# The copy of the kept scan state moves from ScalarE to VectorE, behind VectorE's half of the next b

**Profile.** One profiled execution on the slowest core, in us unless ns is written; L12 is line 12 of the kernel. 1 busy time (PEld: TensorE's weight loads), 2 busy tenths in 40 slices (PEclk: granted clock), 3 DMA queues, 4 the chain that ended last, 5 costly groups with the idle time before them and its releaser, 6 DMA issues.

```text
span 1254.1 us, 18744 instructions
## 1 busy us (share of the span) xinstructions
PE 1098.0 (88%) x5712; PEld 713.8 (57%) x5712; DVE 1025.5 (82%) x1284; ACT 642.4 (51%) x1150; POOL 1019.7 (81%) x627
## 2 busy tenths in 40 slices
PE   4878888889877978898789998789898999999998
PEld 2445645566555546466655565545675565667654
DVE  2626977998698979979996888987987788979985
ACT  3365536565566346464474547563546545546431
POOL 4044978889899979878899988888889987989873
PEclk9989999989998999999999999999989999999999
DMA  7316565655656674665557576547555777776584
GB/s 270 124 53 227 187 193 169 191 176 163 217 177 219 199 261 155 202 210 180 166 172 251 198 252 209 171 146 264 175 146 181 223 253 246 227 243 212 188 253 154
DMA packets 131683, 247.66 MB, mean 197 GB/s; under 512 B 15456, under 2 KB 15584, under 8 KB 130560
## 3 DMA queue, kind: packets, MB, share of 16 engines
q1 hardware_dynamic: 131584, 246.47, 61.0%
HBM read 238.28 MB, written 8.13 MB: 196 GB/s over the span
## 4 chain that ended last, share of the span: by engine, by line
PE 30%; DVE 16%; issue 10%; ACT 6%; DVEq 0%; DMA 0%; ACTq 0%
PE pS L899 11%; DVE unit L697 7%; PE pS L911 6%; PE pY L823 5%; DVE unit L687 4%; PE pS L847 3%; ACT pA L547 3%; PE pS L887 2%; PE pS L858 1%; DVE v L764 1%; DVE conv L723 1%; ACT delta L626 1%; PE pS L872 1%; ACT L547 1%; DVE hf L773 1%
## 5 line engine op out<-in xcount | busy, mean ns | idle before, releaser
L456 POOL TENSOR_TENSOR unit<-unit,crow 128x1024 f32<-128x1024 f32 x256 | 603.9, 2359 | 73.5 <-ACT state L555 38.8
L547 ACT ACTIVATE pA<-delta,amat 128x512 f32<-128x512 f32 x512 | 352.4, 690 | 309.9 <-DVE unit L697 309.0
L447 POOL TENSOR_TENSOR unit<-du,brow 128x512 f32<-128x512 f32 x256 | 326.0, 1273 | 47.5 <-DMA brow<-b_rows 46.4
L697 DVE TENSOR_TENSOR_SCAN unit<-pA,state,unit 128x512 f32<-128x512 f32 x256 | 322.3, 1275 | 45.8 <-ACT pA L547 18.7
L697 DVE TENSOR_TENSOR_SCAN unit<-pA,unit 128x512 f32<-128x512 f32 x256 | 307.3, 1216 | 47.9 <-ACT pA L547 39.9
L823 PEld LDWEIGHTS pY<-ident,unit 128*128 128x128 f32 x2048 | 245.6, 143 | 130.3 <-issue 106.3
L823 PE MATMUL pY<-ident,unit 128*128 128x128 f32 x2048 | 289.7, 277 | 15.7 <-POOL unit L456 15.7
L847 PE MATMUL pS<-xnT,win 128*128 128x512 f32 x512 | 249.9, 629 | 35.9 <-DVE hf L773 20.0
L887 PE MATMUL pS<-xhi,wgu 128*128 128x256 f16 x896 | 211.3, 281 | 23.8 <-DVE hf L773 11.0
L899 PE MATMUL pS<-wd,hf 128*128 128x512 f32 x448 | 212.0, 602 | 11.8 <-DVE hf L773 9.6
L887 PE MATMUL pS<-xlo,wgu 128*128 128x256 f16 x896 | 211.0, 281 | 0.0
(11 more groups left out here) (83 smaller groups left out, 786.8 us busy)
## 6 DMA issues: line engine op xcount, KB each, us to landing
brow<-b_rows SPq DMA_DIRECT2D x256, 256.0 KB, 3.9
crow<-c_rows SPq DMA_DIRECT2D x256, 256.0 KB, 4.4
wgu<-w_gu SPq DMA_DIRECT2D x112, 256.0 KB, 4.1
wd<-wdn_rows SPq DMA_DIRECT2D x112, 256.0 KB, 3.6
wd<-w_out SPq DMA_DIRECT2D x68, 256.0 KB, 3.8
win<-w_in SPq DMA_DIRECT2D x64, 256.0 KB, 5.3
acc<-x SPq DMA_DIRECT2D x4, 1024.0 KB, 5.1
xin<-x SPq DMA_DIRECT2D x3, 1024.0 KB, 8.0
```

The lines of the kernel that those rows point to most:

```text
L447: pool.tensor_tensor(unit[:, s % UNITS, 1], du1[:, k % 2], brow[:, s % BROWS], ALU.mult).then_inc(s_b1, 1)
L456: pool.tensor_tensor(unit[:, s % UNITS], unit[:, s % UNITS], crow[:, s % CROWS].unsqueeze(1).broadcast_to([P, Q, T]), ALU.mult).then_inc(s ...
L547: act.activation(pA[j][:], delta[:, k % 2, j], ACT.Exp, scale=amat[:, Q * p + j, n:n + 1]).then_inc(s_exp[j], 1)
L697: dve.tensor_tensor_scan(unit[:, s % UNITS, j], pA[j][:], unit[:, s % UNITS, j], first, ALU.mult, ALU.add).then_inc(s_scan[j], 1)
```

**Old kernel.**

| what | value |
|---|---|
| median of 3 runs | 1259.82 us (1255.84 to 1260.07) |
| profiled execution, its own time | 1255.91 us |
| its span | 1254.1 us |
| PE busy | 1098.0 us (88%) |
| DVE busy | 1025.5 us (82%) |
| POOL busy | 1019.7 us (81%) |
| ACT busy | 642.4 us (51%) |
| granted TensorE clock, mean | 0.968 of full speed |
| first chunk (even), 110 to 378 us: PE, DVE, ACT, POOL busy | 229.98, 233.67, 146.88, 232.60 us |
| third chunk (even), 660 to 958 us: PE, DVE, ACT, POOL busy | 265.69, 255.17, 163.19, 262.71 us |
| chain that ended last | PE 30%, DVE 16%, issue 10%, ACT 6% of the span |

**Reference program.**

```python
# hidden_states (2, 1024, 512), D = 1024 channels, N = 16 states
def step(state, xs):
    d_t, B_t, C_t, u_t = xs
    dA = jnp.exp(d_t[..., None] * A)
    state = dA * state + (d_t * u_t)[..., None] * B_t[:, None, :]
    y_t = jnp.einsum('bdn,bn->bd', state, C_t)
    return (state, y_t)
init = jnp.zeros((hidden_states.shape[0], D, N), hidden_states.dtype)
_, ys = jax.lax.scan(step, init, xs)
...
return x + ssm(layernorm(x)) + ffn(layernorm(x))
```

**Patch.** The copy of the last column leaves ScalarE, where it stood ahead of the decay of half 1, and is made on VectorE at the end of the late half step, after that engine's half of the next step's b. Its semaphore and those that wait for it stay as they were.

```diff
         @block.scalar
-            def keep(s):
-                c, p, n, k = step(s)
-                if c % 2 == 0:
-                    act.wait_ge(s_scan[0], s + 1)
-                    act.wait_ge(s_scan[1], s + 1)
-                    act.copy(state[:, Q * p:Q * p + Q, n:n + 1], unit[:, s % UNITS, :, T - 1:T]).then_inc(s_keep, 1)
...
                 if late and 0 <= s + 1 < STEPS:
                     decay(s + 1, 0)
-                if not late and 0 <= s - 1 < STEPS:
-                    keep(s - 1)
                 if not late and 0 <= s < STEPS:
                     decay(s, 1)
...
         @block.vector
+            def keep(s):
+                c, p, n, k = step(s)
+                if c % 2 == 0:
+                    dve.wait_ge(s_scan[0], s + 1)
+                    dve.wait_ge(s_scan[1], s + 1)
+                    dve.tensor_copy(state[:, Q * p:Q * p + Q, n:n + 1], unit[:, s % UNITS, :, T - 1:T]).then_inc(s_keep, 1)
...
                     if (s + 1) % N == 0:
                         make_du0((s + 1) // N)
                     b0(s + 1)
+                if late and 0 <= s < STEPS:
+                    keep(s)
```

**Forecast.** The prediction took VectorE, GpSimd and TensorE to share the limit in the two even chunks. From 1260 us it took 2 for copies removed, added 6 for VectorE's copies and 2 for the later product: 1266 us, range 1253 to 1279.

**Outcome.** New time over old: 1.0154, so slower.

The change made the kernel slower: 1278.61 us, the median of four runs (1275.61 to 1281.43), against 1259.94 us before (a fourth run has joined the three of the table), a ratio of 1.0154 with a 95% interval of 1.0135 to 1.0173. Ratios and their intervals are estimated from all the runs, so they are near the quotient of the medians (here 1.0148) but not equal to it. The profiled execution took 1276.77 us, its span 1275.0 us.

A forecast was written before the change was run, and what follows sets the result against it.

The forecast's parts named there:

- added: 128 small VectorE copies between b and the next scan: 8 to 23 us of its time, half counted, about 6 us.
- three engines that share the limit: In the even chunks VectorE (87%, 86% busy), GpSimd (87%, 88%) and TensorE (86%, 89%) share the limit; ScalarE is 55% busy.
- The later product: GpSimd's product waits for VectorE's b and copy, shifting 0.4 to 1.2 us in most steps; 2 us counted where TensorE waits.
- ScalarE's relief from the copy: 128 copies of 0.19 us leave ScalarE, ahead of the decay that scans sometimes wait for; 2 us gain credited.
- The way to the other side: ScalarE runs gates and tanh earlier, VectorE's copy hides between b and scan: about 1253 us; faster by over 0.5%: 0.15.

**Why the prediction missed.**

In each step of the recurrence VectorE and GpSimd each write one half of b, the input of the scan; VectorE scans both halves, and GpSimd then multiplies them by C (its product). The change put the copy of a scan's last column between VectorE's b and its next scan. The copy is made only in the two even ones of the four chunks into which the tokens are cut.

The main cause of the measured 1.54%: in these traces a tensor_copy from SBUF to SBUF on VectorE that comes while GpSimd is in its b (1.27 us) or its product (2.36 us) does not run. It waits until that instruction ends, and VectorE's scans wait behind it. The 128 small copies of the change took 67.7 us where their work is about 0.16 us each; 65 of them ended 10 to 40 ns after a GpSimd instruction, and 47 us of their time was waiting, which is also what VectorE's busy time rose by (47.4 us). With the copy made by a one-element reduction in the same place, 128 of them took 0.15 us each and the kernel took 1263.14 us, 1.0032 of before (1.0016 to 1.0048), against 1.0154 (1.0135 to 1.0173) with the copy.

The forecast was 1266 us, range 1253 to 1279 us; the median was 1278.61 us, at the very edge. The side was right (a slower kernel was given a chance of 0.48), the size of the shift three times too small (6 us forecast, 18.7 us by the medians).

- *The step that failed is the term "added": 128 small copies on VectorE at 0.06 to 0.18 us, so 8 to 23 us of its time, half of it on the path, 6 us.* The price was read from VectorE's other small operation, a BATCH_NORM_AGGREGATE of 0.18 us, and a wait for GpSimd was put at nothing. The work alone was priced too high, if anything: as a reduction, which doesn't wait, the 128 operations added 5.0 us to VectorE's busy time. As a copy they added 47.4 us, twice the top of the estimate, and nearly all of it was waiting. What decides is the form of the operation and what GpSimd does meanwhile, not how many elements it moves. The share that reaches the end was judged about right: of the 47 us, 14.9 and 8.1 us showed in the two even chunks, about half, and none in the odd ones. Part of the rest was absorbed where the scans would have waited for ScalarE's decay anyway: that wait fell from 58.6 to 48.1 us.
- *GpSimd was listed as 87% and 88% busy in these chunks, only as one of three engines that share the limit.* It was also, as an estimate, how often a copy at an arbitrary moment would meet a busy GpSimd. In the change only 65 of 128 waited: the product itself waits for the copy, and 44 of the 63 others came while GpSimd stood idle. With an extra copy of no use and without that tie, 96 of 128 waited and the kernel took 1342.66 us, 1.068 of before (1.063 to 1.073). With the tie put in, though it is one wait more, it took 1276.12 us, 1.0135 (1.0088 to 1.0182).
- *The later product reaches the end where TensorE waits for it, 2 us.* The product did come later, and no cost can be measured: with the copy left on ScalarE and the product alone held until after b, the kernel took 0.9992 of before (0.9977 to 1.0007). The likely reason is the one that the prediction gave, that GpSimd's own b runs ahead of the scans. In the trace before, in the two even chunks, it ended 6 us before its scan in the median, and less than 1.2 us before in 9 of 128 steps. This was not tested by itself.
- *ScalarE's relief from the copy, 2 us gained.* No run isolated it. With the copy on ScalarE and an extra reduction on VectorE the kernel took 1.0013 of before (0.9992 to 1.0033); with the reduction as the only copy, so with ScalarE relieved, 1.0032 (1.0016 to 1.0048). These show no gain from the relief, and can't exclude a fraction of a per cent.
- *The way to the other side, 1253 us: the copy hides in the hand-over between b and scan.* The operation as such does nearly hide: an extra reduction in that place costs at most 0.3%. The copy's wait doesn't hide, and no run came out faster than before by more than its interval.

The Trainium skill, "SBUF — State Buffer", section "Who interferes with whom", gives a mechanism for this: VectorE and GpSimd share a pair of SBUF ports, a copy or cast that enters a 2-port mode needs it, the lock is exclusive for a whole instruction, and a `tensor_reduce` on trn2 never takes it. The runs here agree on both forms: 0.15 us up to 2.42 us for the copy, 0.15 us throughout for the reduction. A copy can stay out longer than the one instruction that it met, as the last section shows. The same section says that issue order decides who blocks; the drop from 1.068 to 1.0135 by holding the product agrees. By the section "Mode 2×_2P — use both read ports for one tensor" of the Trainium skill's "VectorE: DVE Perf Modes" an operand in PSUM, the other on-chip memory, rules that mode out; no run here tried the copy from PSUM. The ports themselves are seen in no trace: what is shown is which form waits, and for what.

What stays open: the 0.32% that the reduction in place of the copy still costs. In its one trace the even chunks took only 0.5 and 1.1 us more than before. 5.3 us came in the second chunk, in which no copy is made, at a granted clock of 0.94 instead of 0.96; the extra reduction shows the same (6.5 us there, 0.94). Why that chunk grew stays open, and so does how much of the change's own loss goes through the clock, which in the first chunk fell from 0.96 to 0.94.

**What to carry to other kernels.**

Before moving an operation to VectorE, look at what GpSimd does at that moment and at the form of the operation: a tensor_copy between SBUF tiles, however small, can last as long as GpSimd's instruction (2.36 us here, for 0.15 us of work) or longer, and a scan loop right behind it pays for it. In a profile the sign is a group whose longest and mean are far above its shortest (2419 and 529 ns against 151), with no idle time before it, and ends that coincide with another engine's. Such a wait counts as busy time. Where such an operation must stay on VectorE, a form that doesn't wait costs little here (a reduction over one element: 1.0032 instead of 1.0154); where such a copy stayed, a wait that keeps the long GpSimd product from starting first brought the kernel from 1.068 to 1.0135.

**What the runs showed of the hardware that was not expected.**

A waiting copy isn't always let in when the GpSimd instruction that it met has ended. In the changed kernel one waited through the end of the product and all of the b behind it (2.42 us). In the kernel with the extra copy one took 5.95 us: it came during a product and went through the b and the next product behind it as well, to the end of the b after that (its end at 358.55, that b's at 358.53).

```profile
351.41 2.36 POOL L457 TENSOR_TENSOR unit<-unit,crow 128x1024 f32<-128x1024 f32 x1
...
352.60 5.95 DVE L803 COPY spare<-amat 128x2 f32<-128x2 f32 x1
...
353.72 1.28 POOL L448 TENSOR_TENSOR unit<-du,brow 128x512 f32<-128x512 f32 x1
354.94 2.36 POOL L457 TENSOR_TENSOR unit<-unit,crow 128x1024 f32<-128x1024 f32 x1
357.24 1.29 POOL L448 TENSOR_TENSOR unit<-du,brow 128x512 f32<-128x512 f32 x1
```

L448 is GpSimd's b here and L457 its product. They follow each other without a gap in the record. That a gap is needed is not shown, as other copies were let in between two such instructions: one of 2.31 us ended at 301.51 us, the product at 301.49, with the b already recorded from 301.45. A copy that starts first is not held up either: in the kernel with the extra copy, twelve copies of 0.15 to 0.16 us began 6 to 23 ns before a product did, and one began 9 ns after a b and ran inside it. And two copies of 0.16 us in the changed kernel ran inside a GpSimd instruction on 12 elements per partition (2.28 us), so not every instruction of GpSimd keeps a copy out all the way.

The scans and VectorE's b never showed such a wait: with 128 copies on VectorE as without, b took 674 ns on average and 693 ns at most, and no scan took more than 1.29 us. Each of them reads one of its two large inputs from PSUM; whether that is the reason was not tested.
